# GNN with an expert FFN on one core: POOL's lead in two gathers is cut to 6 pairs and to 8 tiles

### What is the reference?

```python
def _L0_gnn_ref(x, W, edge_row, edge_col, edge_val):
    h = jnp.einsum('nd,od->no', x, W)
    msgs = edge_val[:, None] * h[edge_col]
    out = jax.ops.segment_sum(msgs, edge_row, num_segments=N_NODES)
    return out
...
# x: (6250, 256) fp32; src, dst: (100000,) int32; edge_weight: (100000,)
x = x + _L0_gnn_ref(_layernorm(x, axis=-1), L0_gnn_W, src, dst, edge_weight)
x = x + _L0_ffn_ref(_layernorm(x, axis=-1)[None], ...)[0]
```

### What was edited?

POOL may issue a pair of the second gather once the pair 6 before it has been used, where it was the one 16 before it. The last ring turn keeps 16, as TensorE's final increments of `used` expect; it is taken out of the loop, and DVE computes its number. In the static gather a tile waits for the one 8 before it, not 16. The buffers and everything else stay as they are.

```diff
--- before.py
+++ after.py
@@ -145,6 +145,7 @@
 
         quad_i = sb("quad_i", [1, NW + 1], i32)
         rings_i = sb("rings_i", [1, 1], i32)
+        last_ring_i = sb("last_ring_i", [1, 1], i32)
 
         soon_i = sb("soon_i", [1, 2], i32)
 
@@ -355,6 +356,7 @@
         FIRST_BATCHES = FIRST * NBATCH
 
 
+        FIRST_AHEAD = 8
         PLACE_TILES, SORT_TILES = 48, 136
 
         def tiles_by_batch(n):
@@ -384,6 +386,7 @@
 
 
         PR = GR // 2
+        AHEAD = 6
         hbuf = sb("hbuf", [P, 1 + PR, 2, D], fp32)
         ix = sb("ix", [P, GR], i32)
         marks = sb("marks", [P, 2, GR], fp32)
@@ -460,16 +463,20 @@
 
         def gather_gpsimd(pool):
             pool.wait_ge(tables_ready, FBLK + 1)
-            def body(i):
+            def body(i, ahead):
                 for j in range(PR):
                     if j % (PR // 2) == 0:
                         pool.wait_ge(ix_set, i * 2 + (j // (PR // 2) + 1))
-                    await_turn(pool, used, i, PR, j + 1)
+                    await_turn(pool, used, i, PR, j + 1 + PR - ahead)
                     pool.sem_inc(pool_steps, 1)
                     for k in range(2):
                         pool.indirect_dma_start(hbuf[:, 1 + j, k, :], None, xn_dram,
                                                 bass.IndirectOffsetOnAxis(ap=ix[:, 2 * j + k:2 * j + k + 1], axis=0)).then_inc(xn_gathered[j], 16)
-            ring_turns(pool, body)
+            last = pool.value_load(last_ring_i[0:1, 0:1], min_val=2, max_val=TT // GR - 1)
+            body(0, AHEAD)
+            with pool.Fori(1, last) as i:
+                body(i, AHEAD)
+            body(last, PR)
 
         def gather_vector(dve):
             v = nc.vector
@@ -731,8 +738,8 @@
                         pool.wait_ge(tables_ready, 1)
                     if s == RH - 4:
                         pool.wait_ge(tables_ready, FBLK)
-                    if s >= RH:
-                        pool.wait_ge(first_used, s - RH + 1)
+                    if s >= FIRST_AHEAD:
+                        pool.wait_ge(first_used, s - FIRST_AHEAD + 1)
                     pool.sem_inc(pool_steps, 1)
                     pool.indirect_dma_start(fbuf[:, s % RH, :], None, xn_dram,
                                             bass.IndirectOffsetOnAxis(ap=fdst_i[:, s:s + 1], axis=0)).then_inc(xn_gathered[s % RH], 16)
@@ -1035,6 +1042,7 @@
                     v.scalar_tensor_tensor(rings_i[:], soon_i[:, 1:2], 1.0, rings_i[:], ALU.add, ALU.max)
                     link(v.tensor_scalar(last_i[:], last_i[:], 2, None, ALU.arith_shift_right))
                     v.tensor_scalar(quad_i[:, 1:NW + 1], last_i[:], 2.0, 1.0, ALU.mult, ALU.add)
+                    v.tensor_scalar(last_ring_i[:], rings_i[:], -1.0, None, ALU.add)
 
                 def pairs_of(n, pairs):
                     step = 2 if n >= FIRST_BATCHES else pairs
```

### What did one profiled run look like?

How to read it: one execution, slowest core, us unless ns; L and a number is a source line. 1 busy time by engine, 2 the same in 40 slices (tenths; PEclk the granted TensorE clock), 3 DMA queues, 4 the chain that set the end, 5 groups by cost and what they waited for, 6 DMA issues and landing times. The chain is left out here.

```text
span 2404.0 us, 33977 instructions
## 1 busy us (share of the span) xinstructions
PE 1508.3 (63%) x7875; PEld 1206.6 (50%) x7876; DVE 970.1 (40%) x2547; ACT 645.8 (27%) x1788; POOL 1204.3 (50%) x1170
## 2 busy tenths in 40 slices
PE   5256977564445565555565546464644799998975
PEld 3245866452334343333343434343433799897864
DVE  7995799472112222222222132121317333332338
ACT  5741266330000110101010100101015344443456
POOL 0045558786655555555555444545552355454434
PEclk9595589686668676877677767677876999999988
DMA  4112212224522222222222222222236222224346
GB/s 154 62 54 82 77 52 66 72 66 142 179 79 72 70 70 70 70 70 70 70 70 70 70 61 65 72 66 74 72 70 190 86 71 77 94 85 159 118 145 229
DMA packets 121466, 215.63 MB, mean 90 GB/s; under 512 B 21001, under 2 KB 82756, under 8 KB 121281
## 3 DMA queue, kind: packets, MB, share of 16 engines
q0 software_dynamic: 52864, 140.45, 19.9%
q1 hardware_dynamic: 53664, 56.14, 7.0%
q10 hardware_dynamic: 14880, 18.35, 2.3%
HBM read 172.32 MB, written 42.54 MB: 89 GB/s over the span
## 5 line engine op out<-in xcount | busy, mean ns | idle before, releaser
L470 POOL DMA_INDIRECT hbuf<-xn_rows,ix x640 | 614.9, 961 | 574.2 <-DVE ix L420 217.8
L549 PE MATMUL bank<-hbuf,picks 128*128 x1640 | 535.1, 477 | 549.8 <-SPq L458 274.4
L549 PEld LDWEIGHTS bank<-hbuf,picks 128*128 128x128 f32 x1640 | 363.6, 237 | 714.1 <-issue 660.4
L491 DVE TENSOR_SCALAR picks<-iota_two,marks 128x256 f32<-128x256 f32 x640 | 239.5, 420 | 920.6 <-remote 616.4
L737 POOL DMA_INDIRECT fbuf<-xn_rows,first_tables x196 | 230.1, 1174 | 130.0 <-PE bank L1261 66.9
L627 ACT ACTIVATE agg<-bank 128x256 f32<-128x256 f32 x49 | 18.8, 385 | 863.3 <-PE bank L549 565.5
L1845 PE MATMUL bank<-rowsT,w_sb 128*128 128x128 f32 x1744 | 216.3, 278 | 19.1 <-issue 19.1
L1845 PEld LDWEIGHTS bank<-rowsT,w_sb 128*128 128x128 f32 x1744 | 212.2, 193 | 31.0 <-issue 26.3
L1855 PE MATMUL bank<-w_sb,hT 128*128 128x256 f32 x872 | 209.2, 382 | 0.9 <-ACT hT L1803 0.6
L1781 POOL DMA_INDIRECT expert_out<-y_sb,to_i x112 | 111.4, 995 | 192.6 <-DVE y_sb L1890 188.0
L1279 PE MATMUL bank<-work 128*128 128x192 bf16 x1568 | 154.8, 254 | 75.2 <-DVE work L1067 57.1
(11 more groups left out here) (293 smaller groups left out, 1729.0 us busy)
## 6 DMA issues: line engine op xcount, KB each, us to landing
w_sb<-in_L_ffn_w_dram ACTq DMA_DIRECT2D x28, 512.0 KB
hbuf<-xn_rows,ix POOLq DMA_INDIRECT x640
first_sums<-x SPq DMA_DIRECT2D x49, 128.0 KB
first_sums_back<-first_sums SPq DMA_DIRECT2D x7, 896.0 KB
xn_rows<-xn SPq DMA_DIRECT2D x7, 896.0 KB, 4.6
x<-in_x_dram SPq DMA_DIRECT2D x6, 896.0 KB
ya<-expert_out SPq DMA_DIRECT2D x5, 896.0 KB, 5.3
yb<-expert_out SPq DMA_DIRECT2D x5, 896.0 KB, 7.2
```

The lines of the kernel that those rows point to most:

```text
L470: pool.indirect_dma_start(hbuf[:, 1 + j, k, :], None, xn_dram, bass.IndirectOffsetOnAxis(ap=ix[:, 2 * j + k:2 * j + k + 1], axis=0)).then_ ...
L491: s = v.tensor_scalar(picks[:, j % 2, k, :], iota_two[:], marks[:, 0, 2 * j + k:2 * j + k + 1], marks[:, 1, 2 * j + k:2 * j + k + 1], ALU. ...
L549: m = nc.tensor.matmul(bk[q][:, 0:D], picks[:, j, k, q * P:(q + 1) * P], hbuf[:, ds(place + j, 1), k, :].rearrange("p s d -> p (s d)"), st ...
```

### What were the times without the change?

| what | before |
|---|---|
| time, median of 3 runs | 2398.8 us (2397.54 to 2410.63) |
| profiled execution, its own time | 2405.79 us |
| its span | 2404.0 us |
| mean granted TensorE clock | 0.787 |
| TensorE matmul busy | 1508.3 us (63%) |
| POOL busy | 1204.3 us (50%) |
| DVE busy | 970.1 us (40%) |
| static gather, first and last issue | 184.8 to 612.7 us |
| second gather, first and last issue | 625.3 to 1801.8 us |

### What was expected?

The prediction took POOL's gather issue and stalls, not TensorE's matmuls, to bound the second gather. From 2399 us it took 90 for shorter pauses, added 25 for the shared quad and 8 for the static gather: 2342 us, range 2240 to 2440.

### What happened to the run time?

The edit saved 8.7% of the run time.

The kernel takes 2195.8 us (median of 4 runs) where the one before took 2404.7 us in the runs beside it: 209 us less, a ratio of 0.913 with a 95% interval of 0.9085 to 0.9183.

What follows compares the result with a forecast made beforehand.

Steps and rivals of the forecast that it cites:

- Where the limit lies: Second gather: POOL's issue takes 806 us, the other some 375 us are stalls; TensorE's 535 us of matmul does not bind.
- The wait for the index half goes: Second gather: with a lead of 6 the index half, waited for 217.8 us before, is always set in time.
- A cycle of 6 pairs, some 53 pauses: Second gather: 15.1 us of issue plus a pause make 20.4 us per 6 pairs, some 53 pauses over 320 pairs.
- The length of a pause: Second gather: 4.2 us until TensorE restarts plus 1.1 us for its first pair; about 285 us in place of 375.
- Completions that lag: Second gather: the shorter stream may keep completions from lagging, which would give more; no size given.
- 25 us back for the quad that two windows share: Second gather: the quad shared by two windows, released only in the next one, takes back some 25 us.
- 5 to 10 us lost in the static gather: Static gather: the lead of 8 lets interleaved scatters out some tiles later, losing 5 to 10 us at the sort's end.
- The strongest way to the other side: Second gather: 53 pauses stay 8.3 us, 440 us for 375, time about 2470 us; chance of slower by over 0.5% 0.27.

### Why was the prediction wrong?

It forecast faster, at 2342 us with a range of 2240 to 2440; the time is 2195.8. Of the 146 us between them, 97 lie in the pauses (187 us gained in place of 90), 25 in a term for a shared quad and about 20 in the static gather (12 us gained in place of 8 lost).

**Where the limit lies: right.** It said that POOL's stalls, not the matmuls, bound the second gather, over a floor of 806 us of issue. The matmul time stayed at 536 us, and 187 of the 188 us gained there are pauses of POOL.

**The wait for the index half goes: right.** It fell from 217.8 to 12.7 us.

**A cycle of 6 pairs, some 53 pauses: right in number.** There are 55, and 35 of the 56 streams have 12 gathers. The reason given, that the lead of 6 sets the cycle, is wrong, so the number was luck: with a lead of 4 and of 8 pairs most streams have 12 gathers as well, as six pairs pass between most pauses whatever the lead.

**The length of a pause: wrong, and the main miss.** It took 4.2 us until TensorE restarts and 1.1 us for its first pair, 5.3 us or 285 us in all. The pauses have a median of 3.2 us and a mean of 3.5 (193 us in 55), so some 90 us of the gain were left out of the sum. The reason behind it was wrong as well: it had TensorE idle until POOL paused, with its next pair still to be computed before POOL may go on. In fact the pair's matmuls had been issued long before and, by their modelled ends, were done; what POOL and DVE lacked was their signal. In the kernel after it comes 2.4 us after the stream's last gather (median), and 0.8 us later POOL issues. The main cause of the measured outcome is this: in the kernel before, POOL ran on to the end of an index half, and then had to wait 2.9 us for the late signals and another 6.7 us (medians) while DVE and TensorE walked on to the next index half, from which the missing signals had kept them; 380 us in 40 pauses. The prediction had that walk as two to three pairs, which fits the pause it was read from; over all 40 the median is 4.5. Now POOL stops at `used` inside a half, resumes with the first signal, and the walk is done beside its issuing: 193 us in 55 pauses. A kernel with the lead of 16 pairs, but with about 3 us of other work for POOL once in every 16 gathers, midway between two places of an index half, gained 116 us (2292.1 against 2408.2 us), though the lead was as before and POOL had more to do; with 1 us of such work it gained 31 us. So a break in the stream gains by itself, with the lead untouched; and with leads of 4 and of 8 pairs the kernel took 0.92 of the time before in both cases, against 0.91 with 6.

**Completions that lag: a wrong name for a real effect.** It said that a shorter stream may keep completions from lagging. The landings did not lag: at all 40 pauses of the kernel before, the pair to be taken next had landed more than 10 us before POOL paused, and with a quarter of the bytes in each gather the time was 2375.5 us against 2377.3. It is TensorE's signals that lag.

**25 us back for the quad that two windows share: not found, and no run isolates it.** The pauses after leave little room for it: apart from one of 12.7 us in the last ring turn, seven are longer than 4.5 us, and together they are 15 us above seven of the median length.

**5 to 10 us lost in the static gather: wrong sign.** With the static gather's lead of 8 tiles alone the kernel took 2396.6 us against 2408.2, some 12 us less. POOL's last gather there was issued at 601.2 us in place of 612.7. The start of the second gather says the same: 597 to 606 us in the four traces with the static lead of 8, 616 to 625 us in the four with 16. Which of the scatters or waits gave that wasn't tried.

The strongest way to the other side, pauses that stay at 8.3 us and a time of about 2470 us, would have needed the walk to stay in each pause; in the kernel after, DVE begins the picks of just one pair before POOL goes on in 51 of the 55.

The Trainium skill's page "Perfetto Trace Analysis", in the summary of what the profiler reports for each engine, has the end of a TensorE instruction as an estimate. That fits this trace, where matmuls end, by their rows, over 12 us before their signal is seen: a chain read from ends of matmuls alone, as in the prediction, puts such a wait on the wrong thing.

### What carries over to other kernels?

Where an engine is named as released by another that had long been done, compare the releaser's end with the start of what it released, beside what a third engine was doing; a signal can be late where data is not. If POOL issues gathers in long unbroken streams and other engines need TensorE's signals to go on, let POOL wait on that very signal every few gathers, and not on something that other engines must first work their way to. How far ahead it may run (4, 6 or 8 pairs here, within about 1% of each other) matters much less than that it stops at the right signal.

### What did the runs show of the hardware?

TensorE's updates of semaphores come late while POOL issues indirect gathers every 1.26 us and has done so for over 6 us; those of ScalarE and VectorE do not. The table has the time from an instruction's end to the recorded update, in the second gather of the kernel before. For TensorE it takes the three semaphores that are raised once a window, for the others all that they raise; an update that the record lacks is left out.

```
                                    n    median   over 1 us
TensorE, POOL idle                  27   0.014    0
TensorE, stream up to 6 us old      53   0.014    6
TensorE, stream over 6 us old       45   6.3      44     (longest 14.9 us)
ScalarE, at all times              193   0.009    0
  of these, stream over 6 us old    27   0.009    0
VectorE, at all times              329   0.011    0
  of these, stream over 6 us old    32   0.011    0
```

Of the 44, 24 are recorded while the stream still runs, and 20 after its end, 2.9 us behind it in the median. With a quarter of the bytes it is much the same: 47 of the 49 updates in streams over 6 us old are over 1 us late, the median is 4.2 us. In the kernel after they are late as well (117 of 117, median 6.6 us): the change did not mend this, it made it cheaper. With the lead of 4 pairs fewer are late (35 of 52, median 2.6 us). The ends of matmuls are modelled, so these records leave open whether the matmul itself finishes late or only its update is delivered late; they leave open too what in POOL's issuing does it, and why just six pairs pass from one pause to the next with leads of 4, 6 and 8 pairs.

The Trainium skill's page "TensorE: Matmul & The Clock Gate", under "The cost: per-tile semaphore tail", has 26.3 ns for each increment by the matmuls of a packed group, as they are made one after another. With POOL idle this trace is below that (0.014 us from a matmul's modelled end to the record of its update); in POOL's streams it is microseconds, and here the measurement decides. The Trainium skill's page "SBUF — State Buffer", under "SBUF: two separate sides", has the engines' access to the buffer disjoint from that of DMAs, so that neither slows the other; the run with a quarter of the bytes, at 0.999 of the time before, agrees as far as the bytes go.
